# Eleven of sixteen sequences arrive transposed; first row of scales, row maxima and weight means move forward

### What does this kernel compute?

```python
h = _layernorm(x)
Q, K, V = h @ Wq.T + bq, h @ Wk.T + bk, h @ Wv.T + bv          # 128 -> 128
attn = softmax(Q @ K.T / sqrt(128))                            # 256 x 256 per sequence
x = x + _layernorm(attn @ V)
h = _layernorm(x)
x = x + _layernorm((silu(h @ wg.T) * (h @ wu.T)) @ wd.T)       # hidden 384
```

### What was edited?

- Five sequences are near and eleven far. The far ones go in groups (5), (6,7), (8,9), ... (14,15) instead of four pairs. xT of sequences 5 to 7 is loaded ahead of the gate/up weights; the rows of the first two groups are stored and broadcast ahead of the xT loads of 8 to 11 and of 12 to 15 and of the down weights. The statistics of a far pair are aggregated one step later than before, relative to its use.
- In the head: the negated row means of the three projection weights come from ScalarE copies with an accumulated sum, and no longer from two VectorE instructions. The first exponent bias is made ahead of `stats1(4)`, `normalise1(2)` is split around `score_maxima(0)`, `stats1(1)` is ahead of `normalise1(0)`, and the transposes of sequence 2 come after the scores of 1. ScalarE copies the combined weights (`wqk_bias`) before the first `xnT`. TensorE's warm-up is 9 matmuls on a zeroed tile in place of 15 transposes of the identity.

```diff
@@ -39,7 +39,8 @@
     out_view = out.rearrange("b (p j) d -> p b (j d)", j=J)
     X_LOADS = [(0, 1), (1, 2), (2, 4), (4, 8), (8, 12), (12, 16)]
     NEAR = NB - xT_in.shape[1]
-    XT_LOADS = [(8, 12), (12, 16)]
+    XT_LOADS = [(5, 8), (8, 12), (12, 16)]
+    FAR_GROUPS = [(5, 6), (6, 8), (8, 10), (10, 12), (12, 14), (14, 16)]
 
     ctx = ExitStack()
     with ctx:
@@ -70,7 +72,7 @@
         rstd_far = sb("rstd_far", [P, (NB - NEAR) * J])
         w_raw = sb("w_raw", [P, 3, D])
         b_raw = sb("b_raw", [P, 3])
-        w_sum = sb("w_sum", [P, 3])
+        w_means = sb("w_means", [P, 3, D])
         w_neg_mean = sb("w_neg_mean", [P, 3])
         w_cen = sb("w_cen", [P, 3, D + 1])
 
@@ -250,9 +252,17 @@
 
             return NEAR <= b < NB
 
-        def pair_tiles(b):
-
-            return slice((b - NEAR) * J, (b - NEAR + GB) * J)
+        def far_tiles(lo, hi):
+
+            return slice((lo - NEAR) * J, (hi - NEAR) * J)
+
+        def group_of(b):
+
+            return next(g for g, (lo, hi) in enumerate(FAR_GROUPS) if lo <= b < hi)
+
+        def group_first(b):
+
+            return next((g for g, (lo, hi) in enumerate(FAR_GROUPS) if lo == b), None)
 
         def xnT_of(b):
 
@@ -297,27 +307,31 @@
                 lo, hi = XT_LOADS[n]
                 sp.dma_start(xT_sb[:, lo - NEAR:hi - NEAR], xT_in[:, lo - NEAR:hi - NEAR]).then_inc(xT_loaded[n], 16)
 
-            def spread_rstd(b):
-
-                q = (b - NEAR) // GB
-                sp.wait_ge(rstd_far_ready, q + 1)
-                sp.dma_start(rstd_rows[q], rstd_far[:, pair_tiles(b)]).then_inc(rstd_stored, 16)
-                sp.wait_ge(rstd_stored, (q + 1) * 16)
-                if q >= 2:
-                    sp.wait_ge(xnT_scaled, (q - 1) * GB)
-                sp.dma_start(rstd_bc[:, q % 2], rstd_rows[q].rearrange("p t -> (p t)").unsqueeze(0).to_broadcast([D, GB * S])
-                             ).then_inc(rstd_bc_loaded[q % 2], 16)
+            def spread_rstd(g):
+
+                lo, hi = FAR_GROUPS[g]
+                row = rstd_rows[g, 0:(hi - lo) * S]
+                sp.wait_ge(rstd_far_ready, g + 1)
+                sp.dma_start(row.rearrange("(p t) -> p t", p=P), rstd_far[:, far_tiles(lo, hi)]).then_inc(rstd_stored, 16)
+                sp.wait_ge(rstd_stored, (g + 1) * 16)
+                if g >= 2:
+                    sp.wait_ge(xnT_scaled, FAR_GROUPS[g - 2][1] - NEAR)
+                sp.dma_start(rstd_bc[:, g % 2, 0:(hi - lo) * S], row.unsqueeze(0).to_broadcast([D, (hi - lo) * S])
+                             ).then_inc(rstd_bc_loaded[g % 2], 16)
 
             load_x(0)
             sp.dma_start(b_raw[:], bqkv_in).then_inc(bqkv_loaded, 16)
             for n in range(1, len(X_LOADS)):
                 load_x(n)
+            load_xT(0)
             sp.dma_start(wguT_int[:], wguT_in).then_inc(wgu_loaded, 16)
-            for n in range(len(XT_LOADS)):
-                load_xT(n)
+            spread_rstd(0)
+            load_xT(1)
+            spread_rstd(1)
+            load_xT(2)
             sp.dma_start(wdT_int[:], wdT_in).then_inc(wd_loaded, 16)
-            for b in range(NEAR, NB, GB):
-                spread_rstd(b)
+            for g in range(2, len(FAR_GROUPS)):
+                spread_rstd(g)
 
             def store(m, u):
                 for n, part in enumerate(halves(m)):
@@ -383,20 +397,22 @@
                 pool.wait_ge(ssq_x_ready, b + 1)
                 nc.gpsimd.tensor_tensor(var_all[:, u, LN2], ssq_x[:, u], d_eps_col[:], ALU.add).then_inc(var2_ready, 1)
 
-            def far_pair(b):
-
-                if b % GB or not is_far(b):
-                    return
-                q, at = (b - NEAR) // GB, pair_tiles(b)
-                pool.wait_ge(mv_far_ready, q + 1)
-                nc.gpsimd.tensor_tensor(var_far[:, at], mv_far[:, at, 1], eps_col[:], ALU.add).then_inc(var_far_ready, 1)
-                pool.wait_ge(var_far_ready, q + 1)
-                nc.gpsimd.tensor_tensor(rstd_far[:, at], var_far[:, at], minus_half[:, 0:GB * J], ALU.pow).then_inc(rstd_far_ready, 1)
-                nc.gpsimd.tensor_tensor(neg_mean[:, b * J:(b + GB) * J], mv_far[:, at, 0], minus_one[:], ALU.mult)
+            def far_power(b):
+
+                g = group_first(b)
+                if g is None:
+                    return
+                lo, hi = FAR_GROUPS[g]
+                at, n = far_tiles(lo, hi), (hi - lo) * J
+                pool.wait_ge(mv_far_ready, g + 1)
+                nc.gpsimd.tensor_tensor(var_far[:, at], mv_far[:, at, 1], eps_col[:, 0:n], ALU.add).then_inc(var_far_ready, 1)
+                pool.wait_ge(var_far_ready, g + 1)
+                nc.gpsimd.tensor_tensor(rstd_far[:, at], var_far[:, at], minus_half[:, 0:n], ALU.pow).then_inc(rstd_far_ready, 1)
+                nc.gpsimd.tensor_tensor(neg_mean[:, lo * J:hi * J], mv_far[:, at, 0], minus_one[:, 0:n], ALU.mult)
 
             def step_a(i, u):
                 v = 1 - u
-                far_pair(i + 6)
+                far_power(i + 5)
                 variance2(i - 3, v)
                 moments1(i + 5, v)
                 if runs(i - 1, NB):
@@ -405,6 +421,9 @@
                     pool.wait_ge(var2_ready, i - 2)
                 if i + 5 < NEAR:
                     pool.wait_ge(means_ready, i + 6)
+                if i == 0:
+                    pool.sem_inc(rstd_ready, 1)
+                    return
                 norms = slice(LN1 if i + 5 < NEAR else LNO, LN2 + 1 if i >= 1 else LN1 + 1)
                 var, rstd = (t[:, v, norms].rearrange("p l j -> p (l j)") for t in (var_all, rstd_all))
                 nc.gpsimd.tensor_tensor(rstd, var, minus_half[:, 0:var.shape[1]], ALU.pow).then_inc(rstd_ready, 1)
@@ -452,11 +471,16 @@
             act.wait_ge(const_ready, 10)
             nc.scalar.activation(table_load[:, 0:1], minus_half[:, 0:1], ACT.Exp)
 
+            act.wait_ge(wqkv_loaded, 16)
+            for n in range(2):
+                nc.scalar.activation(w_means[:, n], w_raw[:, n], ACT.Copy, scale=-1.0 / D,
+                                     accum_out=w_neg_mean[:, n:n + 1]).then_inc(w_mean_ready, 1)
             act.wait_ge(bqkv_loaded, 16)
             nc.scalar.activation(w_cen[:, 1, D:D + 1], b_raw[:, 1:2], ACT.Copy, scale=QK_SCALE).then_inc(bias_scaled, 1)
             nc.scalar.activation(bq_scaled[:], b_raw[:, 0:1], ACT.Copy, scale=QK_SCALE).then_inc(bias_scaled, 1)
-            act.wait_ge(wqkv_loaded, 16)
-            act.wait_ge(w_mean_ready, 1)
+            nc.scalar.activation(w_means[:, 2], w_raw[:, 2], ACT.Copy, scale=-1.0 / D,
+                                 accum_out=w_neg_mean[:, 2:3]).then_inc(w_mean_ready, 1)
+            act.wait_ge(w_mean_ready, 3)
             nc.scalar.activation(w_cen[:, 2, 0:D], w_raw[:, 2], ACT.Identity, bias=w_neg_mean[:, 2:3]).then_inc(w_v_centred, 1)
 
             def mean_squares(b, u):
@@ -604,9 +628,9 @@
                 act.wait_ge(x1_done, A_END + 1 + FREE)
                 deviations(A_END, 1)
 
-            xnT_out(0, 0)
             act.wait_ge(wqk_ps, 1)
             nc.scalar.activation(wqk_bias[:], bank_s[:, 0:D + 2], ACT.Copy).then_inc(wqk_ready, 1)
+            xnT_out(0, 0)
             nc.scalar.activation(wcv_bias[:, 0, 0:1], bank_s[:, D:D + 1], ACT.Copy).then_inc(wcv_ready, 1)
             act.wait_ge(wqk_ready, 1)
             run_phase_a(act, step_a, -2)
@@ -616,6 +640,7 @@
 
         @block.vector
         def _(dve):
+            nc.vector.memset(warm_tile[:], 0.0).then_inc(warm_ready, 1)
             dve.sem_inc(x1_done, FREE)
             dve.sem_inc(y_done, FREE)
 
@@ -671,7 +696,7 @@
                     if b == lo:
                         dve.wait_ge(x_loaded[n], 16)
                 if b >= NEAR + GB and 0 in tiles_of_step:
-                    dve.wait_ge(mv_far_ready, (b - NEAR) // GB)
+                    dve.wait_ge(mv_far_ready, group_of(b - GB) + 1)
                 for j in tiles_of_step:
                     last = nc.vector.bn_stats(st_far[:, b % 2, j], x_sb[:, bass.ds(b * J + j, 1), :])
                 if J - 1 in tiles_of_step:
@@ -679,12 +704,14 @@
 
             def means_far(b):
 
-                if b % GB or not is_far(b):
-                    return
-                dve.wait_ge(st_far_done, b - NEAR + GB)
-                for n in range(GB):
+                g = group_first(b)
+                if g is None:
+                    return
+                lo, hi = FAR_GROUPS[g]
+                dve.wait_ge(st_far_done, hi - NEAR)
+                for n in range(lo, hi):
                     for j in range(J):
-                        last = nc.vector.bn_aggr(mv_far[:, (b + n - NEAR) * J + j], st_far[:, n, j])
+                        last = nc.vector.bn_aggr(mv_far[:, (n - NEAR) * J + j], st_far[:, n % 2, j])
                 last.then_inc(mv_far_ready, 1)
 
             def means1(b, u):
@@ -716,12 +743,13 @@
                 for n, (lo, hi) in enumerate(XT_LOADS):
                     if isinstance(b, int) and b == lo:
```

(77 more changed lines are left out.)

### What does the profiler show before the change?

The page is one execution under the profiler, slowest core; times in us unless marked ns, Lnnn a source line. Parts: engine busy times, 40 slices in busy tenths (PEclk is TensorE's granted clock), DMA queues, the critical chain, the costliest instruction groups (busy, mean ns, idle before and its releaser), DMA issues.

```text
span 114.6 us, 2624 instructions
## 1 busy us (share of the span) xinstructions
PE 105.3 (92%) x714; PEld 95.1 (83%) x714; DVE 88.3 (77%) x298; ACT 80.9 (71%) x305; POOL 52.3 (46%) x120
## 2 busy tenths in 40 slices
PE   4779899999999999999999999999999999999900
PEld 4668699999999999999978689898989898989900
DVE  0689999885998899999893899696969695928440
ACT  5233777999999999998899998829292828373510
POOL 4356546678595954444443077804040404033350
PEclk9999999999999999999999999999999999999995
DMA  2899800040501113000000000001020202020431
GB/s 64 240 353 383 333 3 6 1 94 1 74 21 54 43 18 77 0 0 9 0 0 0 0 0 6 0 25 70 6 86 0 92 0 94 6 92 2 141 115 28
DMA packets 6526, 7.26 MB, mean 63 GB/s; under 512 B 1136, under 2 KB 5616, under 8 KB 6512
## 3 DMA queue, kind: packets, MB, share of 16 engines
q1 hardware_dynamic: 6368, 6.89, 19.6%
q10 hardware_dynamic: 144, 0.20, 0.5%
HBM read 4.98 MB, written 2.11 MB: 62 GB/s over the span
## 4 chain that ended last, share of the span: by engine, by line
PE 77%; DVE 7%; ACT 5%; DMA 3%; issue 2%; POOL 2%; POOLq 0%; DVEq 0%
PE bank_o L1038 11%; PE bank_o L1088 8%; PE bank_p L1088 8%; PE bank_q L995 6%; PE bank_v L1001 6%; PE bank_p L1027 6%; PE bank_k L1014 5%; PE bank_q L1072 5%; PE bank_v L1072 5%; PE bank_s L1014 5%; PE bank_k L1072 4%; PE bank_s L1072 4%; PE bank_t L1059 3%; DMA x_sb<-in_L_attn_x 3%; POOL rs_y L428 2%
## 5 line engine op out<-in xcount | busy, mean ns | idle before, releaser
L410 POOL TENSOR_TENSOR rstd_all<-var_all,minus_half 128x4 f32<-128x4 f32 (+2 forms) x24 | 23.2, 968 | 7.0 <-ACT square_o L473 3.0
L1038 PE MATMUL bank_o<-cv,pT 128*128 128x129 f32 x128 | 17.7, 281 | 0.0
L1038 PEld LDWEIGHTS bank_o<-cv,pT 128*128 128x128 f32 x128 | 15.5, 191 | 0.7 <-ACT pT L511 0.7
L426 POOL TENSOR_TENSOR ve_y<-ms_y,eps_col 128x4 f32<-128x4 f32 (+1 forms) x8 | 1.6, 198 | 25.4 <-ACT square_y L559 25.3
L826 DVE SCALAR_TENSOR_TENSOR hid<-silu_g,bank_k 128x512 f32<-128x512 f32 x12 | 8.2, 686 | 6.2 <-ACT silu_g L549 5.8
L484 ACT ACTIVATE square_x<-x_sb,neg_mean 128x128 f32<-128x128 f32 x32 | 12.6, 404 | 0.0
L826 DVE SCALAR_TENSOR_TENSOR hid<-silu_g,bank_s 128x512 f32<-128x512 f32 x12 | 8.2, 685 | 5.0 <-ACT silu_g L549 4.5
L1088 PEld LDWEIGHTS bank_o<-wdT,hid 128*128 128x128 f32 x96 | 11.6, 192 | 0.3
L1088 PE MATMUL bank_o<-wdT,hid 128*128 128x128 f32 x96 | 11.8, 275 | 0.0
L511 ACT ACTIVATE pT<-bank_p 128x512 f32<-128x512 f32 x16 | 9.6, 598 | 2.8 <-PE bank_p L1027 2.7
L1088 PEld LDWEIGHTS bank_p<-wdT,hid 128*128 128x128 f32 x84 | 10.2, 192 | 0.3
(11 more groups left out here) (122 smaller groups left out, 277.8 us busy)
## 6 DMA issues: line engine op xcount, KB each, us to landing
x_sb<-in_L_attn_x SPq DMA_DIRECT2D x3, 512.0 KB, 6.1
out_x<-y_out SPq DMA_DIRECT2D x6, 256.0 KB, 2.1
xT_sb<-in_L_attn_xT SPq DMA_DIRECT2D x2, 512.0 KB, 8.1
rstd_bc<-rstd_rows SPq DMA_DIRECT2D x4, 256.0 KB, 4.1
wguT_int<-in_L_ffn_w_gate_upT SPq DMA_DIRECT2D x1, 384.0 KB, 7.5
out_x<-y_out SPq DMA_DIRECT2D x3, 128.0 KB, 1.7
x_sb<-in_L_attn_x SPq DMA_DIRECT2D x2, 128.0 KB, 2.8
x_sb<-in_L_attn_x SPq DMA_DIRECT2D x1, 256.0 KB, 4.1
```

Source lines behind the costliest of these rows:

```text
L410: nc.gpsimd.tensor_tensor(rstd, var, minus_half[:, 0:var.shape[1]], ALU.pow).then_inc(rstd_ready, 1)
L1038: last = nc.tensor.matmul(bank_o[u][:, j * (D + 1):(j + 1) * (D + 1)], pT[:, u, t, j * P:(j + 1) * P], cv[:, u, t, 1:D + 2], start=(t == 0 ...
```

### How fast was the old version?

| | |
|---|---|
| time, three runs | 116.49, 118.98, 118.99 us (median 118.98) |
| profiled execution | 116.49 us, its span 114.6 us |
| PE busy | 105.3 us, 92% |
| DVE / ACT / POOL busy | 77% / 71% / 46% |
| PE, 14.8 to 58 us | busy 43.2 of 43.2 us |
| DVE, 9.0 to 14.8 us | busy 5.60 of 5.80 us |
| DMA share, 6 to 9 / 9 to 14.8 / 14.8 to 22 us | 1.05 / 0.87 / 0.02 |
| `rstd_bc` broadcast, 256 KB | 4.1 us from issue to landing (median of 4) |
| `rstd_rows` store, 2 KB | 1.4 us |

### What was predicted before the run?

Bound by VectorE's nearly full head chain until 14.8 us, then by TensorE to the end of phase A. Gains of 0.4 and 0.3 to 0.6 us, taken as 1.1: 118.98 - 1.1 = 117.9 us, range 115.2 to 119.0.

### Faster or slower?

New time over old: 1.0355, so slower.

| | before | changed |
|---|---|---|
| median of 12 executions | 118.53 us | 120.45 us |
| lowest to highest | 115.71 to 119.37 us | 119.42 to 122.25 us |
| ratio | | 1.0355, 95% interval [1.0306, 1.0404] |
| profiled execution, its span | 116.49, 114.6 us | 121.22, 119.4 us |

The change makes the kernel 3.6% slower, about 4.1 us of the 116.49. The ratio compares the means of those executions that lie within 1.5% of the quickest of their kernel, here 116.18 and 120.31 us, and so it is larger than the ratio of the medians; the profiled execution of the changed kernel is one of the longer ones left out, with a mean granted clock of 0.962 where those compared have 0.972 to 0.994.

A forecast was written before the change was run, and what follows sets the result against it.

The forecast's parts named there:

- The new rows should be in time: Far rows: 3.2 us from aggregate to broadcast, 4.1 us to land; sequence 5's lands near 20, scaled near 20.6 us.
- The other side: Row of 6 and 7: store behind 512 KB of xT, lands near 27, wanted near 24; 121.5 us; slower 0.08.
- Transposes: Phase A: three steps lose their transposes of xn, 3.29 to 3.15 us each, 3 x 0.14 = 0.4 us.
- Head: Before 14.8 us: w_sum and w_neg_mean, 0.65 us, leave VectorE; 0.3 to 0.6 us of that was to arrive.
- The sum of the gains: Whole kernel: Transposes and Head together, 0.7 to 1.0 us, near 0.9%; 1.1 us was subtracted from the base.

### Why was the prediction wrong?

The prediction was 117.9 us, 0.9% less; the kernel became 3.6% slower. The main cause: the rows of scales of the first far sequences reach VectorE too late. In the profile of the changed kernel VectorE waits 1.34 us for the row of sequence 5 and 3.82 us for that of 6 and 7, and TensorE stands for 2.9 us at the projection of sequence 6. With nothing changed but SyncE's order (all loads ahead of the rows) and the shape of sequence 5's 1 KB row (stored and broadcast as 2 KB, 16 bytes per partition, like the row of a pair), the same kernel is 0.8% faster than the one before (0.9918, interval 0.9875 to 0.9961), so these two account for the whole loss.

- **"The new rows should be in time": the step that failed.** The prediction took 3.2 us from aggregate to broadcast and 4.1 us to land from a row that had an empty queue and 16 bytes per partition, and had sequence 5's row land near 20 us. It came near 22: SyncE issued the broadcast 3.08 us after the 8-byte store, against 1.44 for the 16-byte store of the kernel before. That SyncE could be held up again at its next issue (2.12 us instead of 0.43) was nowhere in the sum. Together this moved the second store from 17.1, when the powers of 6 and 7 were ready, to 20.2 us. That store then took 3.74 us and its broadcast 4.54, where the row of the kernel before had 1.44 and 4.1.
- **The other side was named and priced, and given too small a chance.** The sentence on the slower outcome had the store of 6 and 7 queue behind the 512 KB of xT, its row land near 27 and be wanted near 24, and the time at 121.5 us. The broadcast landed at 28.5, was wanted at 24.7, and TensorE stood for 2.9 us where 3 were forecast. That the median, 120.45 us, came close to the 121.5 is partly luck: 121.5 is 2.1% above the base of 118.98 us, the median of three, while the quicker executions compared became 3.6% longer. The arithmetic of that sentence came from the same profile as the favourable sum, yet slower got a chance of 0.08. The favourable argument followed only sequence 5, whose row has the queue to itself.
- **Two causes, and both are needed to explain it.** The xT load between the two rows: with all loads ahead of the rows and the narrow row kept, the wait of sequence 6 falls from 3.82 to 0.98 us and the ratio to 1.0082 (interval 1.0024 to 1.0139). The narrow row of sequence 5: with the pair's shape and the load kept between, the first broadcast goes out 1.7 us sooner, but the second store then takes 6.42 us behind the broadcast and the load, the wait of sequence 6 stays at 3.73 us, and the ratio is 1.0187, with an interval (1.0018 to 1.0355) that overlaps the changed kernel's. Both undone give 0.9918, and its interval touches neither of the two others. Which half of the narrow shape costs the time, once the loads are ahead, one profile points to: with the narrow store kept and only the broadcast made 2 KB wide, SyncE is held up as before, yet the span is 114.2 us, as with both undone.
- **The clock, which the prediction left out.** Behind the stand TensorE's granted clock is 0.51 for 6.9 us in the profile of the changed kernel, the lower of its two levels, 1.2 GHz. With 24 idle transposes in the stand it stays at 1.00 and the scores of sequence 7 begin 2.1 us sooner. The Trainium skill ("TensorE: Matmul & The Clock Gate", Part 1) has an idle TensorE fall back to 1.2 GHz; this trace agrees, with 0.51 behind a stand of 2.9 us. Most of the 3.6% is there without it: the quickest execution of the changed kernel has a mean granted clock of 0.994 over a span of 117.6 us, which leaves room for about 1.4 us at half clock (an estimate, 0.006 x 117.6 / 0.5), and yet it is 3.0 us longer than the 114.6 us of the kernel before. How much the clock adds in the other executions stays open: the ratio with the stand filled is 1.0267, interval 1.0154 to 1.0380, which overlaps the changed kernel's.
- **Transposes: right.** Each step without a transpose of a normalised sequence was forecast 0.14 us shorter. The steps went from 3.29 us to 3.15 and 3.18 in the changed kernel, and to 3.15 three times with both causes undone.
- **Head, the part before the first full step: right in mechanism, too large.** Of 0.65 us taken off VectorE 0.3 to 0.6 were to arrive; 0.14 did (scores of sequence 2 at 15.02 us, before at 15.16). In the profiles of the six other kernels, which have nearly the same head, they begin between 14.96 and 15.17 us, so the gain is 0 to 0.2 us. The weights were centred 0.71 us sooner and the first exponent bias came 0.46 us sooner, but cv of sequence 1, behind all the statistics on VectorE, started at 12.91 us and not sooner than 12.89, and the weights of the second value projection waited 0.33 us for it. The prediction had pointed at that instruction and still counted most of the gain.
- **The sum of the gains** was put at 0.9%, or 1.1 us. Its own terms, 0.7 to 1.0 us, are 0.6 to 0.8% of the base of 118.98 us; and the lower end of the range, 115.2 us, should have been 115.4 (116.49 - 1.1). With both causes undone 0.8% was measured, but its nearness to 0.9% is luck: the terms as measured, 0.42 us of transposes and 0.14 of the head, make 0.5%, and a wait of 1.17 us for the row of 6 and 7 is left, after which the scores of sequence 7 begin only 0.13 us sooner than in the kernel before. Where the rest of the 0.8% comes from no run shows.

### What carries over to other kernels?

When work is moved to a path that runs through DRAM, follow every item of it, with the queue as the change leaves it: when it is ready, what was issued on that queue ahead of it, and when its reader comes. The first item of a stream has the queue to itself; the second has the first one's broadcast and whatever load was put between in front of it. And when the sentence that argues against a forecast is worked out from the same rows as the sum, it deserves a chance of the same order.

### What did the runs show of the hardware?

- A 2 KB store to DRAM let SyncE go on 1.44 us after its issue with an empty queue, after 4.48 us behind one 256 KB broadcast, and after 6.42 us behind that broadcast and a 512 KB load. The Trainium skill ("DMA: Bandwidth & Descriptors", "Queues, rings and completion order") has each DMA engine consume its ring in order and the semaphore's increment land only after every earlier write of that engine; the three numbers agree with it.
- A store of 8 bytes per partition let SyncE issue the broadcast only after 2.9 to 3.2 us, and the issue behind the broadcast then took 1.9 to 2.2 us instead of 0.3 to 0.4, whether it was a 512 KB load or a 2 KB store. It happened in all five kernels that store 8 bytes and in neither of the two that store the same values padded to 16. The transfer is not what lasts: in the packet records of the changed kernel's trace the 128 packets of 8 bytes and the 16 semaphore writes behind them are done by 15.6 us, 1.0 us after the store's issue, as they are with 16 bytes. The DMA engines were nearly idle meanwhile (share 0.10 from 16.0 to 17.6 us). In all five kernels a 16 KB packet of an instruction queue starts at 17.2 to 17.5 us, takes 2.3 to 2.7 us, and the held-up issue ends 0.2 us after it; in the two others such a packet comes at 19.7 and 20.3 us and takes 0.9. Whether that is the cause of the second hold-up or comes of the same thing was not tested, and what SyncE does in the first no run shows.
- With all loads ahead, a 128 KB broadcast of a 1 KB row, issued at 17.76 us, landed after 4.5 us, no sooner than the 256 KB broadcasts of 2 KB rows (median 3.8 us in the same kernel).
